# A four-layer transformer block: POOL's clears and conversions moved, group norm on raw sums, layer norms on halves

### Which function is being tuned?

```python
    x = x + jnp.tanh(g_xattn[1]) * _L1_xattn_ref(_layernorm(x, axis=-1), ctx_1024, ...)
    x = x + jnp.tanh(g_ffn[1]) * _L1_ffn_ref(_layernorm(x, axis=-1), ...)
    x = x + jnp.tanh(g_xattn[2]) * _L2_xattn_ref(_layernorm(x, axis=-1), ctx_1024, ctx_1024, ...)
    x = x + jnp.tanh(g_ffn[2]) * _L2_ffn_ref(_layernorm(x, axis=-1), ...)
    x = x + jnp.tanh(g_xattn[3]) * _L3_xattn_ref(_layernorm(x, axis=-1), ctx_1024, ctx_1024, ...)

        def act_quant(x):                      # both feed-forwards, layers 1 and 2
            scale = 127.0 / jnp.clip(jnp.max(jnp.abs(x), axis=-1, keepdims=True), 1e-05)
            return jnp.clip(jnp.round(x * scale), -128, 127) / scale

        qk = jnp.einsum('bhsd,bhtd->bhst', qh, kh) / jnp.sqrt(jnp.float32(dh))   # layer 2's attention, 8 heads of 16
        C = qk * D
        normalizer = jnp.maximum(jnp.abs(jnp.sum(C, axis=-1, keepdims=True)), jnp.exp(-max_log_D))
        h = jnp.einsum('bhst,bhtd->bhsd', C / (normalizer + EPS_BACKEND), vh)
        mean = jnp.mean(h, axis=-1, keepdims=True)
        var = jnp.var(h, axis=-1, keepdims=True)
        h_norm = (h - mean) / jnp.sqrt(var + EPS_NORM)
```

### What was edited?

Layer norms 0 to 4: statistics, rate and shift on two halves of eight tiles, all statistics first. Clears of layer 1's query blocks go behind that stage's layer norm, in eight pieces. The bf16 conversion of the context goes from POOL to ScalarE in four pieces, inside the loop of layer 1's feed-forward. The clears and the filling of layer 2's keys and values go to POOL in layer 1's feed-forward, tile by tile, with the loads of the keys; `values2` is a buffer of its own for nine tiles. The token scales take two dependent steps for four. In layer 2's attention the mean is taken of the raw sums; the square of the normalizer's reciprocal enters the variance, and the square root of ScalarE becomes a power on POOL, 32 elements wide. In layer 3's attention the clear goes behind POOL's additions.

```diff
@@ -194,11 +197,18 @@
     k.w_int3 = [dead[:, NTOK + i * D:NTOK + (i + 1) * D] for i in range(4)]
     k.scales3, k.ints3 = (ctx.enter_context(k.nc.semaphore(n)) for n in ("scales3", "ints3"))
     k.arena = ctx.enter_context(k.nc.sbuf_tensor("arena", [P, 8, NTOK], k.f32))
+    room = ctx.enter_context(k.nc.sbuf_tensor("values2", [P, 9 * V2], k.f32))
+    k.v1 = [room[:, t * V2:(t + 1) * V2] if t < 9 else k.arena[:, 5, (t - 9) * V2:(t - 8) * V2] for t in range(NT)]
+    k.ks2 = k.arena[:, 3:5, :]
 
 
 def tiles(q):
     return range(q * TQ, (q + 1) * TQ)
 
+
+
+def pair(h):
...
@@ -209,37 +219,35 @@
         dve.wait_ge(k.ln_rstd, n * NQ + q + 1)
         k.nc.vector.tensor_scalar(dst[:, t, :], src[:, t, :], k.rstd[:, t:t + 1], k.shift[:, t:t + 1], k.ALU.mult, k.ALU.add).then_inc(k.ln_last, 1)
 
-    for q in range(NQ):
-        for t in tiles(q):
+    for h in range(2):
+        for t in pair(h):
             i = k.nc.vector.bn_stats(out=k.stats[:, t, :], in_=src[:, t, :])
         i.then_inc(k.ln_stats, 1)
-        dve.wait_ge(k.ln_stats, n * NQ + q + 1)
-        for t in tiles(q):
+        dve.wait_ge(k.ln_stats, n * 2 + h + 1)
+        for t in pair(h):
             i = k.nc.vector.bn_aggr(out=k.mv[:, t, :], in_=k.stats[:, t, :])
         i.then_inc(k.ln_mv, 1)
-        if q >= 1:
-            last_tile(q - 1)
-        if behind and q >= 2:
-            behind(q - 2)
-    last_tile(NQ - 1)
-    if behind:
-        behind(NQ - 2)
-        behind(NQ - 1)
+    for h in range(2):
+        for q in (2 * h, 2 * h + 1):
+            last_tile(q)
+        if behind:
+            for q in (2 * h, 2 * h + 1):
+                behind(q)
 
 
 def norm_gpsimd(k, pool, n):
 
     G, ALU = k.nc.gpsimd, k.ALU
-    for q in range(NQ):
-        a, b = q * TQ, (q + 1) * TQ
-        at = 2 * (n * NQ + q)
-        pool.wait_ge(k.ln_mv, n * NQ + q + 1)
+    for h in range(2):
+        a, b = h * NT // 2, (h + 1) * NT // 2
+        at = 2 * (n * 2 + h)
+        pool.wait_ge(k.ln_mv, n * 2 + h + 1)
         G.tensor_scalar(k.shift[:, a:b], k.mv[:, a:b, 0], -1.0, None, ALU.mult)
         G.tensor_scalar(k.rstd[:, a:b], k.mv[:, a:b, 1], LN_EPS, None, ALU.add).then_inc(k.pool_ln, 1)
         pool.wait_ge(k.pool_ln, at + 1)
         G.tensor_tensor(k.rstd[:, a:b], k.rstd[:, a:b], k.minus_half[:, a:b], ALU.pow).then_inc(k.pool_ln, 1)
         pool.wait_ge(k.pool_ln, at + 2)
-        G.tensor_tensor(k.shift[:, a:b], k.shift[:, a:b], k.rstd[:, a:b], ALU.mult).then_inc(k.ln_rstd, 1)
+        G.tensor_tensor(k.shift[:, a:b], k.shift[:, a:b], k.rstd[:, a:b], ALU.mult).then_inc(k.ln_rstd, 2)
 
 
...
@@ -1070,9 +1078,12 @@
 
         @block.gpsimd
         def _(pool):
-            nc.gpsimd.memset(qs[:, :, :], 0.0).then_inc(qs_zero, 1)
+            norm_gpsimd(k, pool, 0)
+            for j in range(2):
+                for q in range(NQ):
+                    i = nc.gpsimd.memset(qs[:, j, q * W:(q + 1) * W], 0.0)
+            i.then_inc(qs_zero, 1)
             nc.gpsimd.memset(vblk[:, :, :, :, :], 0.0).then_inc(qs_zero, 1)
-            norm_gpsimd(k, pool, 0)
 
...
@@ -1325,13 +1336,11 @@
                                          k.x[:, a:b, :], k.ALU.mult, k.ALU.add).then_inc(x_done, 1)
 
 
-def token_scales(k, own, amax, inv, scale, factor):
+def token_scales(k, own, amax, inv, scale):
 
     V, ALU = k.nc.vector, k.ALU
-    own(V.tensor_scalar(amax, amax, 1e-5, None, ALU.max))
-    V.tensor_scalar(scale, amax, 1.0 / 127.0, factor, ALU.mult, ALU.mult if factor is not None else ALU.bypass)
-    own(V.reciprocal(inv, amax))
-    own(V.tensor_scalar(inv, inv, 127.0, None, ALU.mult))
+    own(V.tensor_scalar(scale, amax, 1e-5, 1.0 / 127.0, ALU.max, ALU.mult))
+    own(V.reciprocal(inv, scale))
 
...
@@ -1346,10 +1355,11 @@
         a, b = 2 * g, 2 * g + 2
         dve.wait_ge(hid_done, b)
         own(V.tensor_reduce(amax2[:, a:b], hid[:, a:b, :], axis=k.X, op=ALU.max, apply_absolute_value=True))
-        token_scales(k, own, amax2[:, a:b], inv2[:, a:b], r2[:, a:b], mg)
+        token_scales(k, own, amax2[:, a:b], inv2[:, a:b], r2[:, a:b])
         for t in (a, a + 1):
             i = V.tensor_scalar(hid[:, t, :], hid[:, t, :], inv2[:, t:t + 1], ROUND, ALU.mult, ALU.add)
         i.then_inc(rounded, 1)
+        V.tensor_scalar(r2[:, a:b], r2[:, a:b], mg, None, ALU.mult)
 
     def integers(act, g):
...
@@ -1414,22 +1425,69 @@
     f = quantized_down(k, "1", hid, hq, hqT, w2q, amax2, inv2, r2, mg)
     hid_done = f.hid_done
 
+    wide = k.arena[:, 3, :]
+
+    def halves_of(ap, b):
+        return ap.rearrange("p (t b n) -> p t b n", t=NT, b=2)[:, :, b, :]
+
     with nc.Block() as block:
+        @block.sync
+        def _(sp):
+            sp.wait_ge(k.ks_zero, 2)
+            for j in range(2):
+                for b in range(2):
+                    sp.dma_start(halves_of(k.ks2[S * b:S * (b + 1), j, :], b), halves_of(k.ins["ctxT"][S * j:S * (j + 1), :], b)).then_inc(k.ks_loaded, 16)
+
         @block.gpsimd
         def _(pool):
             nc.gpsimd.memset(xqT[:, 0, :].rearrange("p (b n) -> p b n", b=B)[:, :, 0:1], 0.0)
             nc.gpsimd.memset(xqT[:, 2, :].rearrange("p (b n) -> p b n", b=B)[:, :, S - 1:S], 0.0).then_inc(pad_done, 1)
             norm_gpsimd(k, pool, 1)
 
-            G, wide = nc.gpsimd, k.arena[:, 3, :]
+            G = nc.gpsimd
             pool.wait_ge(k.scales3, 1)
             for i, name in enumerate(WS3):
                 G.tensor_scalar(col[name], col[name], k.inv3[:, 1 + i:2 + i], ROUND, ALU.mult, ALU.add)
-            G.tensor_scalar(wide, k.ctxT[:, :], k.inv3[:, 0:1], ROUND, ALU.mult, ALU.add).then_inc(rounded3, 1)
-            pool.wait_ge(rounded3, 1)
+            for q in range(NQ):
+                c = slice(q * W, (q + 1) * W)
+                G.tensor_scalar(wide[:, c], k.ctxT[:, c], k.inv3[:, 0:1], ROUND, ALU.mult, ALU.add).then_inc(rounded3, 1)
+            pool.wait_ge(rounded3, NQ)
             for i, name in enumerate(WS3):
                 G.tensor_scalar(k.w_int3[i], col[name], ROUND, None, ALU.subtract).then_inc(k.ints3, 1)
-            G.tensor_scalar(k.ctx_int3, wide, ROUND, None, ALU.subtract).then_inc(k.ints3, 1)
+
+            def heads(t, rows, b):
+                return k.v1[t][rows, :].rearrange("p (h b n) -> p h b n", h=H2, b=2)[:, :, b, :]
+
+            def cleared(ts):
+                for t in ts:
+                    i = G.memset(k.v1[t], 0.0)
+                i.then_inc(k.v_zero, 1)
+
+            def filled(ts):
+                for t in ts:
+                    for b in range(2):
+                        rows = slice(S * b, S * (b + 1))
+                        G.memset(heads(t, rows, b)[:, :, HD2:HV2], 1.0)
+                        i = G.tensor_copy(heads(t, rows, b)[:, :, 0:HD2], k.ctx[rows, t, :].rearrange("p (h d) -> p h d", h=H2))
+                i.then_inc(k.v_done, 1)
+
+            cleared(range(9))
+            pool.wait_ge(k.v_zero, 1)
+            filled(range(9))
+            pool.wait_ge(k.v_done, 1)
+            pool.wait_ge(f.hq_done, 2)
+            for q in range(NQ):
+                i = G.memset(k.ks2[:, 1, q * W:(q + 1) * W], 0.0)
+            i.then_inc(k.ks_zero, 1)
+            pool.wait_ge(f.hq_done, 4)
+            cleared(range(9, NT))
+            pool.wait_ge(k.v_zero, 2)
+            filled(range(9, NT))
+            pool.wait_ge(k.v_done, 2)
+            pool.wait_ge(k.ints3, 4 + NQ)
+            for q in range(NQ):
+                i = G.memset(k.ks2[:, 0, q * W:(q + 1) * W], 0.0)
+            i.then_inc(k.ks_zero, 1)
 
...
@@ -1453,6 +1511,10 @@
                 if g >= 2:
                     f.turn_back(act, g - 2)
                 f.integers(act, g)
+                if 2 <= g < 2 + NQ:
+                    c = slice((g - 2) * W, (g - 1) * W)
+                    act.wait_ge(rounded3, g - 1)
+                    nc.scalar.activation(k.ctx_int3[:, c], wide[:, c], ACT.Identity, bias=k.minus_round[:, :]).then_inc(k.ints3, 1)
             f.turn_back(act, NP - 2)
             f.turn_back(act, NP - 1)
...
@@ -1541,10 +1603,9 @@
 
     nc, ALU, ACT, col, ps = k.nc, k.ALU, k.ACT, k.col, k.ps
     flat = k.arena[:, :, :].rearrange("p s n -> p (s n)")
-    HV, TH = HD2 + 1, NT * H2
-    v1 = flat[:, 0:2 * TH * HV].rearrange("p (t h b n) -> p t h b n", t=NT, h=H2, b=2)
-    raw = k.scoped("raw2", [P, TH * HV], k.f32)[:, :].rearrange("p (t h n) -> p t h n", t=NT, h=H2)
-    at = [2 * TH * HV]
+    HV, TH = HV2, NT * H2
+    raw = flat[:, 0:TH * HV].rearrange("p (t h n) -> p t h n", t=NT, h=H2)
+    at = [TH * HV]
 
...
@@ -1602,28 +1665,24 @@
                                        k.prod_buf[:, t % 2, :], ALU.mult, ALU.mult).then_inc(C_done, 1)
 
     with nc.Block() as block:
-        @block.sync
-        def _(sp):
-            sp.wait_ge(ks_zero, 1)
-            for j in range(2):
-                for b in range(2):
-                    sp.dma_start(half(ks[S * b:S * (b + 1), j, :], b), half(k.ins["ctxT"][S * j:S * (j + 1), :], b)).then_inc(ks_loaded, 16)
-
```

(83 more changed lines are left out.)

### Where does the old version spend its time?

How to read it: one execution, slowest core, us unless ns; L and a number is a source line. 1 busy time by engine, 2 the same in 40 slices (tenths; PEclk the granted TensorE clock), 3 DMA queues, 4 the chain that set the end, 5 groups by cost and what they waited for, 6 DMA issues and landing times. The chain is left out here.

```text
span 832.0 us, 10622 instructions
## 1 busy us (share of the span) xinstructions
PE 634.7 (76%) x3344; PEld 469.4 (56%) x3348; DVE 545.2 (66%) x1428; ACT 373.4 (45%) x674; POOL 346.7 (42%) x394
## 2 busy tenths in 40 slices
PE   6848969999999966999946897498614526478893
PEld 5636648888888854677643346365402415343682
DVE  5575636666666648589659676549889877663353
ACT  4564335555555524365423554434548633322230
POOL 5877026666666660001936003765130060316252
PEclk9966989999999968799967997589957657669797
DMA  9000064454344259000000000200000000001213
GB/s 342 39 2 0 1 139 130 128 126 130 126 127 127 89 199 259 2 1 1 2 0 1 1 1 1 51 1 1 1 0 0 1 1 2 1 6 61 72 39 124
DMA packets 31560, 48.53 MB, mean 58 GB/s; under 512 B 7904, under 2 KB 16224, under 8 KB 30480
## 3 DMA queue, kind: packets, MB, share of 16 engines
q1 hardware_dynamic: 30256, 45.28, 18.8%
q0 software_dynamic: 1248, 2.57, 1.0%
HBM read 42.57 MB, written 5.26 MB: 57 GB/s over the span
## 5 line engine op out<-in xcount | busy, mean ns | idle before, releaser
L502 POOL TENSOR_TENSOR act_lo<-w_dn,act_hi 128x512 fp32r<-128x512 f32 x88 | 114.0, 1295 | 99.7 <-ACT act_hi L568 99.7
L724 DVE TENSOR_TENSOR work<-bank,w_ga 128x512 f32<-128x512 f32 x88 | 60.9, 692 | 75.0 <-PE bank L332 62.2
L568 ACT CAST act_hi<-w_dn 128x512 fp32r<-128x512 f32 x88 | 54.6, 621 | 89.9 <-DVE w_dn L733 89.9
L733 DVE TENSOR_TENSOR w_dn<-bank,work 128x512 f32<-128x512 f32 x88 | 59.8, 680 | 0.0
L251 ACT ACTIVATE h<-x,shift,rstd 128x128 f32<-128x128 f32 x72 | 30.3, 483 | 58.3 <-POOL shift L242 58.3
L237 POOL TENSOR_SCALAR shift<-mv 128x4 f32<-128x4 f32 x24 | 7.0, 290 | 118.6 <-DVE mv L218 117.1
L575 ACT ACTIVATE bank<-bank 128x512 f32<-128x512 f32 x88 | 51.1, 580 | 2.8 <-PE bank L332 1.5
L1516 PE MATMUL bank<-w_p,arena 128*128 128x512 f32 x96 | 45.8, 629 | 2.0 <-ACT arena L1442 1.7
L1055 PEld LDWEIGHTS bank<-arena,work 128*128 128x128 f32 x256 | 32.3, 197 | 20.8 <-ACT work L1032 20.2
L330 PE MATMUL bank<-hT_hi,hi_gate 128*128 128x512 f32 x88 | 35.8, 407 | 6.5 <-DVE w_dn L733 5.9
L1279 PE MATMUL bank<-arena 128*128 128x512 f32 x64 | 36.3, 655 | 2.9 <-DVE arena L1168 1.5
(11 more groups left out here) (437 smaller groups left out, 1786.5 us busy)
## 6 DMA issues: line engine op xcount, KB each, us to landing
w_ga<-combine SPq DMA_DIRECT2D x32, 256.0 KB, 3.3
w_ga<-combine SPq DMA_DIRECT2D x16, 224.0 KB, 3.1
w_ga<-combine SPq DMA_DIRECT2D x16, 192.0 KB, 3.0
w_ga<-combine SPq DMA_DIRECT2D x16, 160.0 KB, 2.9
w_ga<-combine SPq DMA_DIRECT2D x16, 128.0 KB, 2.9
w_ga<-combine SPq DMA_DIRECT2D x16, 96.0 KB, 2.6
w_p<-p_dram SPq DMA_DIRECT2D x1, 1536.0 KB, 8.8
sorted_x<-zero SPq DMA_DIRECT2D x1, 1483.5 KB, 22.0
```

Source lines behind the costliest of these rows:

```text
L502: G.tensor_tensor(act_lo[:, i % 3, :], act3[:, i % 3, :], act_hi[:, i % 3, :], ALU.subtract).then_inc(lo_done, 1)
L568: nc.scalar.copy(act_hi[:, i % 3, :], act3[:, i % 3, :]).then_inc(hi_done, 1)
L724: V.tensor_tensor(prod[:, i % 4, :], ups[i % 3][:, :], wb[:, i % NB, :], ALU.mult).then_inc(prod_done, 1)
L733: V.tensor_tensor(act3[:, i % 3, :], gates[i % 3][:, :], prod[:, i % 4, :], ALU.mult).then_inc(act_done, 1)
```

### What were the times without the change?

| | |
|---|---|
| time, median of 3 | 832.38 us (831.9 to 833.95) |
| profiled execution | 833.95 us, span 832.0 us |
| busy in the span | PE 634.7 us (76%), DVE 545.2 (66%), ACT 373.4 (45%), POOL 346.7 (42%) |
| layer 1's attention | from 300 us |
| layer 1's feed-forward | 431 to 508.7 us |
| layer 2's attention | 509.4 to 606.6 us |
| layer 2's feed-forward | 607.5 to 666.5 us |
| layer 3's attention | from 667.3 us |

### What was expected?

It took the serial norm chain at later stages' starts and VectorE, TensorE close behind, in the loops as bounds; -1 -3 -6 -3 -4 -2.5, some -19.5 us, less 2 us for collisions, gave 815 us, range 808 to 829.

### Did it help?

Change in run time: +1.6%.

The changed kernel takes 846.44 us (median of 4, 845.3 to 848.15) against 832.14 us before (831.3 to 833.95): a ratio of 1.0163, 95% interval 1.0139 to 1.0188, so 14.3 us slower. The profiled execution of after has a span of 843.9 us, 11.9 us more than the one of before.

What follows compares the result with a forecast made beforehand.

Steps and rivals of the forecast that it cites:

- the group norm: Layer 2's attention: VectorE loses a multiply and reciprocal per quarter, ScalarE two table loads; at most about 1.3 us per quarter back: -3 us.
- The strongest counter-case: POOL's power costs per element, some 7 us on 32, stalling tiles and tail: about 828 us, 836 with collisions; slower 0.04.
- collisions: POOL's small moved pieces holding VectorE in the loops: 2 us taken off the summed gain of some 19.5 us.
- The start of layer 2's attention: Two clears there hold the last norm tile 7.15 us; moved under the loop of the layer before: -6 us.
- Layer 1's feed-forward: Context conversion moves from POOL to ScalarE, ending a VectorE hold: -5 +2 us, thus -3 in the sum.
- The four conversions on ScalarE: Layer 1's feed-forward loop: four pieces of about 0.5 us, part of the cycle, costing +2 us.
- The token scales: Lose about 0.3 us in each of eight groups of layer 2's feed-forward: -2 us; nothing in layer 1's, TensorE's there.
- Layer 2's feed-forward: Norms on halves give 2 us and token scales 2 us where VectorE is bound: -4 us in the sum.
- Layer 1's attention: Norms on halves, two POOL chains of about 1.9 us instead of four of 2.1: -1 us.
- Layer 3's attention: Norms on halves together with the moved clear: -2.5 us.

### Why was the prediction wrong?

**The main cause.** The square root of the group norm in layer 2's attention was moved from ScalarE to a power of -1/2 on POOL, on 32 elements per partition. It takes 5.44 us each time, and stands in POOL's program ahead of the operands that TensorE needs for the next tile. With only this root put back on ScalarE, together with the small steps and the place of the addition that go with it, the changed kernel took 819.2 us instead of 846.4. With nothing but the new group norm added to the kernel of before it took 855.1 us instead of 832.0. The root on POOL thus costs about 27 us, the whole new group norm 23, and everything else in the change, the mean of raw sums with it, makes the kernel 12.8 us faster.

**The step that failed: the group norm, forecast at -3 us, measured at +23.0 us when added alone.** In the changed kernel its part of layer 2's attention, from the first score tile on VectorE, took 88.54 us instead of 65.49. The forecast counted what VectorE and ScalarE shed per quarter and gave POOL's new work no price in the sum. Half of that reasoning was right: with the root on ScalarE that part of the stage takes 63.0 us instead of 65.5, a gain of 2.5 where 3 had been forecast. It is uneven: one quarter of tiles takes 13.15 us instead of 14.7, the next 11.9 instead of 12.55, and the tail is 1.5 us longer. But ScalarE's two table loads of 1.28 us per root, which the forecast counted as a relief, were in its spare time: they are back in that 13.15 us, and a kernel without them (a multiplication on POOL for the power, one tile later) took 13.15 us as well.

**The strongest counter-case named the right mechanism, and was given the wrong weight and total.** It said: if the power's cost grows with its size (1.04 us on 4 elements against 0.2 for a plain operation), one on 32 takes some 7 us, pauses two tiles by some 5 us each and lengthens the tail by 6. Measured: 5.44 us, two quarters longer by 8.8 and 9.8 us, the tail by 6.7. So its power was too dear and its pauses were still too short. A single width shows neither that a cost is fixed nor that it grows, and the forecast let the sum and the likeliest time take the cheap reading. Its total was not added up either: 815 us and 5 + 5 + 6 us are 831 us, not the 828 it gave, and 831 lies beyond the 829 at which the range ended. It was also laid on top of gains of which 14.5 us were forecast outside the group norm, collisions taken off, and 11.2 came.

**Why the quarters lost 8.8 and 9.8 us and not 5.** Ahead of the root, POOL waits for VectorE's variance, 4.05 us at the first one and 5.37 at the second. POOL works ahead of TensorE by a double buffer (two buffers, filled in turn); this wait uses up that lead, and then the root's 6.5 us fall on TensorE almost whole (a pause of 7.25 us). With the power replaced by a multiplication of the same shape, 0.24 us long, which leaves the root out of the output, the kernel took 827.2 us: 19.2 us less. With the root one tile later and the power kept it took 838.4 us: 8.1 us less. With both it took 822.0 us, 24.5 us less, and the quarter was 13.15 us. The two gains add up to 27.3 us, so they overlap; the length is the larger, and against the kernel with the root on ScalarE 0.9 us of the loop are left to anything else. TensorE's clock adds a part: the granted clock of a quarter was 0.85 of 2.4 GHz instead of 1.00, as it fell to the lower level of 1.2 GHz in the pause. The first matmuls behind the pause took 2.08, 0.63 and 1.47 us instead of 1.12, 0.38 and 1.03, an estimate of 1.65 us for each of the two pauses. With the multiplication in the power's place TensorE still stood 2.05 us at each root; behind the first pause the clock was low and the quarter took 19.0 us, behind the second it was not and the quarter took 15.4.

**The other terms.** Their times are read from one profiled execution of each kernel.
- The start of layer 2's attention, -6 us forecast, -4.3 measured. VectorE's hold of 7.15 us behind POOL's clears is gone, but ScalarE's and TensorE's part of the chain then ends last: ScalarE's last copy of the transposed h comes 13.97 us into the stage (520.01 - 506.04) instead of 18.08 (527.72 - 509.64).
- Layer 1's feed-forward, -3 us before collisions, -5.1 measured. The stage reaches its loop 3.9 us earlier (24.34 us against 28.27 to the first maximum), where 5 had been forecast. The four conversions on ScalarE, forecast at +2 us, were more than paid for: from the first maximum to the last the loop took 40.10 us against 41.30. The token scales have two dependent steps fewer in each of its groups, which the forecast counted as nothing here; no run separates the two.
- Layer 2's feed-forward, -4 forecast, -3.2 measured.
- Layer 1's attention, -1 forecast, no gain measured: +0.9 us, and kernels with the same code in this stage took 131.0 to 132.0 us against 131.0 and 131.1 with the old code. POOL's first half was ready only 0.9 us earlier relative to the stage (305.73 - 300.64 against 306.07 - 300.06). The forecast gave POOL's chain for a half 1.9 us, and it took 2.68, as the power on 8 elements takes 1.67 us and not 1.04. TensorE did not take up h before it had finished 32 matmuls on the context, at about 310 us in both. The forecast had not looked at what TensorE was doing then.
- Layer 3's attention, -2.5 forecast, +1.8 measured (0.6 to 1.8 in the kernels with the same code here). VectorE's scaling of h began 1.3 us earlier in the stage (14.19 us against 15.51), but the clear had moved onto it, 4.21 us instead of 2.35, so it ended 0.5 us later. The forecast asked what the clear left, not what it would meet. The rest arose where a run of 32 matmuls later in the stage took 5.57 us instead of 4.10; the granted clock over them was 0.66 instead of 0.91, and why it was is open.
- Layer 3's feed-forward, not counted, -1.85 measured; its layer norm takes two halves as well.

VectorE's holds and this new collision bear on a rule of the Trainium skill ("SBUF — State Buffer", Who interferes with whom): VectorE's instructions in a two-port mode and GpSimd share a pair of ports that one of them holds for a whole instruction. The trace agrees that the two engines exclude each other: the same VectorE instruction on one norm tile took 7.15 us with POOL's clears beside it, and two of them took 0.60 us together without one. In which mode VectorE was the trace does not show. It does not agree that the hold is that of one instruction. The 7.15 us span two clears in a row, of 3.51 and 3.73 us, and the scaling of h, begun 1.2 us ahead of the first clear, was still lengthened by 1.86 us.

### What carries over to other kernels?

Price an operation that moves to another engine at the shape it will have there; when the trace has it only at another shape, take both readings (fixed and per element) into the sum, and let the range hold the dear one. In an engine's program that feeds a double buffer, the wait ahead of a foreign piece of work (one that does not fill the buffer) counts with the work: both must fit in the lead. Add up the counter-case, and let the range reach it. A clear that is moved away from one victim has to be laid beside what runs at its new place.

### What did the runs show of the hardware?

- POOL's power took 1.04, 1.67 and 5.44 us on 4, 8 and 32 elements per partition: 0.157 us for each element on 0.41 us. A multiplication of 32 elements took 0.24 us. The layer norm on halves has two powers of 1.67 us, 3.34 together, for four of 1.04, 4.16 together.
- Cutting POOL's clears into small pieces did not end VectorE's holds: beside nine clears of 272 elements (2.45 us together) a step that otherwise takes 0.17 us took 2.19 us, and four of 512 elements (1.93 us together) lengthened one of 2.35 us by 1.86 us. So clears in a row acted as one hold. So did the two large ones of the kernel of before, the second of which follows the 3.51 us of the first:

```profile
522.64 3.73 POOL L1617 MEMSET arena<- 128x4352 f32 x1
```

- After the same pause of 2.05 us TensorE's granted clock fell at one root (0.51 over 562.5 to 566.1 us) and stayed at 1.00 at the next.
